# One 616-column exponential for two score steps in batches 0 and 1, with the maxima added by VectorE, and new orders on four engines

## What was changed

In batches 0 and 1 ScalarE no longer reads the scores. VectorE adds the negated maxima to the 308 columns of a step and writes the result to pr (shifted), and one exponential of 616 columns in place on pr serves two steps (wide_exps). A half of ps_s is free after VectorE's addition (a_sub) instead of after the exponentials (a_exp); turn_p waits for a_wide. Batches 2 and 3 keep their four exponentials a step. The lists of all four engines are put in new orders, over the whole kernel; the diff is cut to the functions and to the orders of the attention of batches 0 and 1.

```diff
@@ PE
             def scores(b, s):
...
                 if b > 0 or s > 1:
-                    pe.wait_ge(a_exp, NSTEP * b + s - 1)
+                    pe.wait_ge(*scores_free(b, s))
...
             def turn_p(b, t, c):
-                pe.wait_ge(a_exp, NSTEP * b + 2 * KD * t + (2 if c == 0 else 4))
+                if b < LATE:
+                    pe.wait_ge(a_wide, TPB * KD * b + KD * t + (1 if c == 0 else KD))
+                else:
+                    pe.wait_ge(a_exp, NSTEP * (b - LATE) + 2 * KD * t + (2 if c == 0 else 4))
...
+        def scores_free(b, s):
+            n = NSTEP * b + s - 1
+            return (a_sub, n) if n <= NSTEP * LATE else (a_exp, n - NSTEP * LATE)
@@ ScalarE (exps is now called for batches 2 and 3 only)
+            def wide_exps(b, t, m):
+                act.wait_ge(a_sub, NSTEP * b + 2 * KD * t + 2 * (m + 1))
+                nc.scalar.activation(pr[:, t, m], pr[:, t, m], ACT.Exp).then_inc(a_wide, 1)
@@ VectorE
             def maxima(b, s):
                 dve.wait_ge(a_s, NSTEP * b + s + 1)
-                if b > 0:
-                    dve.wait_ge(a_exp, NSTEP * (b - 1) + s + 1)
+                if b > LATE:
+                    dve.wait_ge(a_exp, NSTEP * (b - 1 - LATE) + s + 1)
...
+            def shifted(b, s):
+                t, m, h = s // (2 * KD), s // 2 % KD, s % 2
+                dve.wait_ge(a_mx, NSTEP * b + s + 1)
+                if b > 0:
+                    dve.wait_ge(a_pTp, TPB * 3 * (b - 1) + 3 * (t + 1))
+                V.tensor_tensor(pr[:, t, m, h * HALF:(h + 1) * HALF].rearrange("p (j k) -> p j k", j=HPS),
+                                ps_s[:, s % 2, 0:HALF].rearrange("p (j k) -> p j k", j=HPS),
+                                mx[:, s].unsqueeze(2).broadcast_to([P, HPS, LK]), ALU.add).then_inc(a_sub, 1)
@@ PE, the order from scores(0, 0) to the start of the first gate_up
-            values(1); scores(0, 0); scores(0, 1); keys(1, 0); bias_through_wo(); scores(0, 2); scores(0, 3)
-            turn_x(1); turn_p(0, 0, 0); keys(1, 1); scores(0, 4); turn_p(0, 0, 1); scores(0, 5); turn_p(0, 0, 2)
-            queries(1); scores(0, 6); scores(0, 7); attend(0, 0); scores(1, 0); turn_p(0, 1, 0); scores(1, 1)
-            turn_p(0, 1, 1); turn_p(0, 1, 2); attend(0, 1); keys(1, 2); scores(1, 2); turn_o(0); scores(1, 3)
-            out_proj(0); scores(1, 4); turn_p(1, 0, 0); scores(1, 5); turn_p(1, 0, 1); keys(1, 3); turn_p(1, 0, 2)
-            scores(1, 6); turn_p(1, 1, 0); scores(1, 7); turn_x2(0); attend(1, 0); route(0); gate_up(0, 0)
+            values(1); scores(0, 0); scores(0, 1); keys(1, 0); bias_through_wo(); scores(0, 2); keys(1, 1)
+            scores(0, 3); scores(0, 4); turn_p(0, 0, 0); turn_x(1); scores(0, 5); turn_p(0, 0, 1); scores(0, 6)
+            turn_p(0, 0, 2); queries(1); scores(0, 7); keys(1, 2); turn_p(0, 1, 0); attend(0, 0); keys(1, 3)
+            turn_p(0, 1, 1); turn_p(0, 1, 2); scores(1, 0); scores(1, 1); attend(0, 1); scores(1, 2); scores(1, 3)
+            turn_o(0); scores(1, 4); out_proj(0); scores(1, 5); turn_p(1, 0, 0); turn_p(1, 0, 1); scores(1, 6)
+            turn_p(1, 0, 2); turn_p(1, 1, 0); scores(1, 7); turn_x2(0); attend(1, 0); route(0); gate_up(0, 0)
@@ ScalarE, the order up to the first gate_tanh
-            norm(0); keys_hi(0, 0); gains_tanh(); keys_hi(0, 1); keys_hi(0, 2); keys_hi(0, 3); queries_hi(0, 0)
-            queries_hi(0, 1); values_out(0); queries_hi(0, 2); values_out(1); queries_hi(0, 3); exps(0, 0)
...
-            bias_gained_out(); queries_hi(1, 2); queries_hi(1, 3); exps(1, 0); weights_hi(1); exps(1, 1)
-            attended_out(0); wr_hi(); keys_hi(1, 1); exps(1, 2); exps(1, 3); keys_hi(1, 2); probs_out(1, 0)
-            exps(1, 4); exps(1, 5); norm2(0); exps(1, 6); x2_hi(0); keys_hi(1, 3); weights_hi(2); norm(2)
-            weights_hi(3); route_exp(0); exps(1, 7); gate_tanh(0, 0); probs_out(1, 1); coefs_out(0); gate_tanh(0, 1)
+            norm(0); keys_hi(0, 0); keys_hi(0, 1); keys_hi(0, 2); queries_hi(0, 0); keys_hi(0, 3); queries_hi(0, 1)
+            values_out(0); values_out(1); wr_hi(); queries_hi(0, 2); queries_hi(0, 3); keys_hi(1, 0); weights_hi(0)
+            gains_tanh(); wide_exps(0, 0, 0); norm(1); wide_exps(0, 0, 1); probs_out(0, 0); wide_exps(0, 1, 0)
+            queries_hi(1, 0); keys_hi(1, 1); probs_out(0, 1); wide_exps(0, 1, 1); queries_hi(1, 1); weights_hi(1)
+            bias_gained_out(); queries_hi(1, 2); values_late(2, 0); queries_hi(1, 3); weights_hi(2); attended_out(0)
+            keys_hi(1, 2); values_late(2, 1); wide_exps(1, 0, 0); keys_hi(1, 3); wide_exps(1, 0, 1); probs_out(1, 0)
+            wide_exps(1, 1, 0); norm2(0); x2_hi(0); norm(2); probs_out(1, 1); route_exp(0); wide_exps(1, 1, 1)
+            gate_tanh(0, 0); coefs_out(0); weights_hi(3); gate_tanh(0, 1); hidden_hi(0, 0); weights_hi(4)
@@ GpSimd, the order up to the first weighted
-            values_zero(); inv_std1(0); keys_spread(0, 0); keys_spread(0, 1); inv_std1(1); keys_spread(0, 2)
-            keys_spread(0, 3); keys_spread(1, 0); keys_spread(1, 1); keys_spread(1, 2); keys_spread(1, 3); biased(0)
-            weights_lo(1); wr_lo(); inv_std1(2); inv_std2(0); keys_spread(2, 0); keys_spread(2, 1); weights_lo(2)
-            weights_lo(3); biased(1); weights_lo(4); weights_lo(5); hidden_lo(0, 0); gate(0, 3); hidden_lo(0, 1)
+            inv_std1(0); values_zero(); keys_spread(0, 0); keys_spread(0, 1); keys_spread(0, 2); keys_spread(0, 3)
+            inv_std1(1); keys_spread(1, 0); keys_spread(1, 1); keys_spread(1, 2); biased(0); keys_spread(1, 3)
+            weights_lo(1); wr_lo(); weights_lo(2); inv_std2(0); keys_spread(2, 0); biased(1); inv_std1(2)
+            keys_spread(2, 1); keys_spread(2, 2); weights_lo(3); hidden_lo(0, 0); keys_spread(2, 3); weights_lo(4)
+            hidden_lo(0, 1); gate(0, 3); weighted(0, 2); inv_std1(3); hidden_lo(0, 2); weighted(0, 3); inv_std2(1)
+            weighted(0, 4); hidden_lo(0, 3); weighted(0, 5); hidden_lo(0, 4); gate(0, 6); weights_lo(5)
...
```

More of the change, by code:

```diff
@@ L221, in build @@
         (a_stat, a_mv, a_eps, a_rstd, a_xh, a_xTp, a_xT, a_q, a_qhi, a_qlo,
-         a_k, a_khi, a_klo, a_kbd, a_v, a_vn, a_s, a_mx, a_exp, a_rden, a_pTp, a_pT_c0, a_pT_c1, a_pT_c2,
+         a_k, a_khi, a_klo, a_kbd, a_v, a_vn, a_s, a_mx, a_sub, a_wide, a_exp, a_rden, a_pTp, a_pT_c0, a_pT_c1, a_pT_c2,
          a_o, a_on, a_oTp, a_oT, a_y, a_xb, a_x1) = sems(
             "a_stat a_mv a_eps a_rstd a_xh a_xTp a_xT a_q a_qhi a_qlo "
-            "a_k a_khi a_klo a_kbd a_v a_vn a_s a_mx a_exp a_rden a_pTp a_pT_c0 a_pT_c1 a_pT_c2 "
+            "a_k a_khi a_klo a_kbd a_v a_vn a_s a_mx a_sub a_wide a_exp a_rden a_pTp a_pT_c0 a_pT_c1 a_pT_c2 "
             "a_o a_on a_oTp a_oT a_y a_xb a_x1")
@@ L578, in pair_gate @@
                     pe.wait_ge(f_xTlo, B)
-                    pe.wait_ge(a_exp, NSTEP * B)
+                    pe.wait_ge(a_exp, NSTEP * (B - LATE))
                 elif m == 1:
@@ L609, in pair_down @@
                     last.then_inc(p_y, 1)
-            keep_warm(62); keys(0, 0); keys(0, 1); turn_x(0); keys(0, 2); keys(0, 3); queries(0); values(0)
-            values(1); scores(0, 0); scores(0, 1); keys(1, 0); bias_through_wo(); scores(0, 2); scores(0, 3)
-            turn_x(1); turn_p(0, 0, 0); keys(1, 1); scores(0, 4); turn_p(0, 0, 1); scores(0, 5); turn_p(0, 0, 2)
-            queries(1); scores(0, 6); scores(0, 7); attend(0, 0); scores(1, 0); turn_p(0, 1, 0); scores(1, 1)
-            turn_p(0, 1, 1); turn_p(0, 1, 2); attend(0, 1); keys(1, 2); scores(1, 2); turn_o(0); scores(1, 3)
@@ L621, in _ @@
[L621 to L635, removed]
@@ L636, in _ @@
-            pair_down(7, 2); pair_down(7, 3); pair_down(8, 2); pair_down(9, 2); pair_down(8, 3); pair_down(9, 3)
+            keep_warm(62); keys(0, 0); turn_x(0); keys(0, 1); keys(0, 2); keys(0, 3); queries(0); values(0)
+            values(1); scores(0, 0); scores(0, 1); keys(1, 0); bias_through_wo(); scores(0, 2); keys(1, 1)
+            scores(0, 3); scores(0, 4); turn_p(0, 0, 0); turn_x(1); scores(0, 5); turn_p(0, 0, 1); scores(0, 6)
+            turn_p(0, 0, 2); queries(1); scores(0, 7); keys(1, 2); turn_p(0, 1, 0); attend(0, 0); keys(1, 3)
@@ new lines, in _ @@
+            turn_p(0, 1, 1); turn_p(0, 1, 2); scores(1, 0); scores(1, 1); attend(0, 1); scores(1, 2); scores(1, 3)
+            turn_o(0); scores(1, 4); out_proj(0); scores(1, 5); turn_p(1, 0, 0); turn_p(1, 0, 1); scores(1, 6)
+            turn_p(1, 0, 2); turn_p(1, 1, 0); scores(1, 7); turn_x2(0); attend(1, 0); route(0); gate_up(0, 0)
+            gate_up(0, 1); turn_coefs(0); turn_p(1, 1, 1); turn_p(1, 1, 2); turn_x(2); gate_up(0, 2); queries(2)
+            attend(1, 1); scores(2, 0); gate_up(0, 3); down(0, 0); turn_o(1); scores(2, 1); scores(2, 2)
@@ new lines, in _ @@
+            gate_up(0, 4); out_proj(1); scores(2, 3); gate_up(0, 5); gate_up(0, 6); turn_p(2, 0, 0); down(0, 1)
```

(101 more changed lines are left out.)

25 lines of the change are left out of this document (removed).

## The computation

```python
def layernorm(x):                      # over the last axis, eps 1e-5
    return (x - mean(x)) / sqrt(var(x) + 1e-5)

def attention(q, k, v):                # 16 heads of 16; q: 256 rows, k, v: 77 rows of 128
    qh = heads(q @ Wq + bq); kh = heads(k @ Wk + bk); vh = heads(v @ Wv + bv)
    attn = softmax(einsum('bhqd,bhkd->bhqk', qh, kh) / 4, axis=-1)
    return concat(einsum('bhqk,bhkd->bhqd', attn, vh)) @ Wo + bo

def ffn(x):                            # 8 experts of width 128, top 2 of a softmax router,
    shared = (silu(x @ shared_gate) * (x @ shared_up)) @ shared_down   # and a shared one of 256
    coef = top2(softmax(x @ router))   # zero for the other six
    return shared + sum(coef[e] * ((silu(x @ gate[e]) * (x @ up[e])) @ down[e]) for e in range(8))

x = x + tanh(g_xattn) * attention(layernorm(x), ctx, ctx)   # x: 32 batches x 256 x 256, ctx: 32 x 77 x 128
x = x + tanh(g_ffn) * ffn(layernorm(x))
```

## Baseline

| | |
|---|---|
| time, median of 3 runs | 171.82 us (171.79 to 172.59) |
| profiled execution, its own time | 172.65 us |
| its span, slowest core | 170.9 us (cores 169.3 to 170.9) |
| mean granted TensorE clock, cores 0 to 7 | 0.99, 0.99, 0.99, 0.998, 0.999, 1.0, 1.0, 1.0 |
| busy: TensorE | 157.6 us, 92% |
| busy: ScalarE | 103.5 us, 61% |
| busy: VectorE | 101.3 us, 59% |
| busy: GpSimd | 98.1 us, 57% |
| chain that ended last | TensorE 44%, ScalarE 20%, GpSimd 13%, issue 9%, VectorE 6%, DMA issue of SyncE 5% |

### Profiler output for the unedited kernel

The page is one execution under the profiler, slowest core; times in us unless marked ns, Lnnn a source line. Parts: engine busy times, 40 slices in busy tenths (PEclk is TensorE's granted clock), DMA queues, the critical chain, the costliest instruction groups (busy, mean ns, idle before and its releaser), DMA issues.

```text
span 170.9 us, 3450 instructions; the slowest of 8 cores (169.3 to 170.9 us)
## 1 busy us (share of the span) xinstructions
PE 157.6 (92%) x1114; PEld 142.2 (83%) x1114; DVE 101.3 (59%) x295; ACT 103.5 (61%) x344; POOL 98.1 (57%) x121
## 2 busy tenths in 40 slices
PE   7696988896999998989989999999899999999993
PEld 7574977785999998979978899879888888998892
DVE  2197466679866684465685375767275429541753
ACT  3349678998998489964989499713712245121510
POOL 8567081488999989956774318708810185813200
PEclk9999699999999999999999999999999999999999
DMA  6781129990007000004301000000603500000003
GB/s 124 214 257 26 33 44 248 289 331 19 0 2 244 8 2 0 4 2 144 107 2 61 0 4 0 0 4 4 211 35 94 215 6 0 0 0 4 0 0 123
DMA packets 5809, 12.22 MB, mean 72 GB/s; under 512 B 832, under 2 KB 2976, under 8 KB 5280
## 3 DMA queue, kind: packets, MB, share of 16 engines
...
## 4 chain that ended last, share of the span: by engine, by line
PE 44%; ACT 20%; POOL 13%; issue 9%; DVE 6%; SPq 5%; DMA 1%; DVEq 0%; ACTq 0%; POOLq 0%
ACT pr L700 9%; PE ps_s L570 8%; PE ps_gu L570 8%; SPq L286 5%; PE ps_d L559 3%; POOL wd L1172 3%; PE ps_gu L537 3%; PE ps_c L467 3%; POOL vbd L1123 2%; PE ps_a L604 2%; PE ps_b L604 2%; PE ps_d L604 2%; ACT vn_room L674 2%; PE ps_c L604 2%; POOL wu L1172 2%
## 5 line engine op out<-in xcount | busy, mean ns | idle before, releaser
L700 ACT ACTIVATE pr<-ps_s,mx 128x77 f32<-128x77 f32 x128 | 35.4, 341 | 6.8 <-DVE mx L880 6.6
L1161 POOL TENSOR_TENSOR pr<-pr,ffn_whole 128x256 f32<-128x256 f32 x16 | 13.2, 853 | 21.2 <-DMA ffn_whole<-coef_scratch 11.5
L1133 POOL TENSOR_TENSOR kbd<-kt,consts 128x616 fp32r<-128x616 f32 x16 | 20.9, 1319 | 7.3 <-PE ps_s L411 4.9
L1167 POOL TENSOR_TENSOR h<-hf,h 128x256 fp32r<-128x256 f32 x20 | 14.7, 736 | 11.2 <-ACT h L771 11.1
L880 DVE TENSOR_REDUCE mx<-ps_s 128x4 f32<-128x308 f32 x32 | 14.9, 471 | 10.3 <-PE ps_s L411 10.2
L537 PE MATMUL ps_gu<-x2T,wg 128*128 128x256 f32 x120 | 18.9, 293 | 0.0
L411 PE MATMUL ps_s<-kbd,qs 128*128 128x308 f32 x64 | 16.6, 351 | 2.2 <-ACT pr L700 1.1
L1150 POOL TENSOR_TENSOR hf<-hf,ffn_whole 128x256 f32<-128x256 f32 x16 | 11.9, 746 | 9.9 <-DVE hf L1005 9.9
L537 PE MATMUL ps_gu<-x2T,wu 128*128 128x256 f32 x120 | 17.5, 281 | 0.0
L559 PE MATMUL ps_d<-wd,h 128*128 128x256 f32 x120 | 17.0, 286 | 0.0
L537 PEld LDWEIGHTS ps_gu<-x2T,wg 128*128 128x128 f32 x120 | 16.0, 189 | 0.2
...
## 6 DMA issues: line engine op xcount, KB each, us to landing
...
```

The costliest lines, as they stand in the source:

```text
L700: last = nc.scalar.activation(pr[:, t, m, at:at + LK], ps_s[:, s % 2, j * LK:(j + 1) * LK], ACT.Exp, bias=mx[:, s, j:j + 1], accum_out=total)
L1133: G.tensor_tensor(kbd[:, :, g].rearrange("p n (j k) -> p n j k", j=HG), kt[:, b, :, g].unsqueeze(2).broadcast_to([P, 2, HG, LK]), key_mask ...
L1161: last = G.tensor_tensor(v[:, n], v[:, n], coef_rows[order[n]][:, m], ALU.mult)
L1167: G.tensor_tensor(h2[:, n_ch % HBUF, 1], hf[:, n_ch % HBUF], f32(h2[:, n_ch % HBUF, 0]), ALU.subtract).then_inc(f_hlo, 1)
```

## Measured

Run time went up by 1.5%.

| | before | after |
|---|---|---|
| time, median | 171.87 us (171.79 to 172.59) | 174.65 us (173.87 to 175.06) |
| ratio | | 1.0147, 95% interval 1.0102 to 1.0192 |
| profiled execution, its own time | 172.65 us | 174.77 us |
| spans of the eight cores | 169.3 to 170.9 us | 165.4 to 173.0 us |
| slowest core: busy TensorE, ScalarE, VectorE, GpSimd | 157.6, 103.5, 101.3, 98.1 us | 159.9, 95.1, 109.2, 95.8 us |

A forecast was written before the change was run, and what follows sets the result against it. The prediction took TensorE as the bound, with only 5.0 us idle between 10 and 50 us to win back; 40% of it, 2.0 us, gave 171.8 - 2.0 = 169.8 us, range 167.6 to 172.3.

The forecast's parts named there:

- idle for 5.0 us: TensorE between 10 and 50 us, attention of batches 0 and 1: busy 34.96 us, so only the idle 5.0 us can come back.
- shorter holds of the score banks: Attention of batches 0 and 1: a step holds its half of ps_s 0.94 us instead of 0.47 + 1.36; gain 2.0 us.
- the start on the inputs, stays: Start of the kernel: TensorE's wait on the inputs was to stay as it was, with no gain counted.
- have nothing to fill but TensorE's last microseconds: New orders outside the attention of batches 0 and 1: only TensorE's last microseconds left to fill, no gain counted.
- forecast 470: VectorE, batches 0 and 1: 16 additions of 308 columns, about 0.47 us each like the maxima, 7.5 us together.
- forecast 680: ScalarE, batches 0 and 1: 8 wide exponentials, about 0.68 us each, 5.4 us together.
- forecast 43: VectorE from 10 to 60 us: busy 35.5 us before, 43 of 50 with the additions.
- ScalarE was to lose about 16 us: ScalarE, batches 0 and 1: 64 exponentials removed, 64 x 0.341 = 21.8 us, against 5.4 us for the wide ones.
- The case for the other side: VectorE late with queued evictions, or GpSimd still pacing the experts; TensorE waits as long or longer, 172.8 us; slower 0.17.

## Afterwards

### Why the prediction was wrong

The forecast was 169.8 us, from 167.6 to 172.3, by this sum: the attention of batches 0 and 1 leaves TensorE idle for 5.0 us, shorter holds of the score banks give back 2.0 us of it, and neither the start nor the new orders elsewhere change anything. The kernel took 174.65 us, against 171.87 before.

- **The main cause.** Two moves at the start of the new orders collide. GpSimd's memset of vbd (4.63 us) went behind the first inverse deviation, to 6.1 to 10.7 us. VectorE's two copies of constants went ahead of its copy of xT, which TensorE's first queries need. On cores where the constants land so late that one of the copies is not done when the memset begins, that copy lasts until the memset ends; on the slowest core it took 4.07 us instead of 0.29, TensorE idled 3.12 us, and its granted clock fell. With the memset alone put back first the kernel took 171.05 us instead of 174.65. With nothing but the new start in the kernel before, it took 176.10 instead of 171.96. Both directions agree: the start costs 3.6 to 4.1 us and turns the sign.
- **The step that failed** is what the sum put at nothing: that "the start on the inputs, stays", and that the new orders elsewhere "have nothing to fill but TensorE's last microseconds". The start did not stay, it cost 3.6 us. The step asked only where orders could win. I read the list between the first scores and the first expert step, and not the first seven steps of each list, where both moves stand. A row of the kernel before pointed there: on its core 6 the copy of ones, begun while GpSimd multiplied the keys, took 1.23 us, and without such a neighbour it takes 0.20 to 0.22.

```profile
8.70 2.51 POOL L1133 TENSOR_TENSOR kbd<-kt,consts 128x616 fp32r<-128x616 f32 x2 [1.89 <-DVE kt L865]
```

```profile
10.05 1.23 DVE L1043 COPY vn_room<-consts 112x64 f32<-112x64 f32 x1
```

- **Copies that wait, and copies that do not.** On core 4 of the kernel after, the copy of xT from PSUM took 0.69 us from 7.94 us on, in the middle of the memset; the copies from SBUF to SBUF waited. A copy of xT that took 2.24 to 2.78 us on other cores was queued behind one of them. The Trainium skill, page "SBUF — State Buffer", section "Who interferes with whom", says that a VectorE operation in a 2-port mode and a GpSimd operation share one port pair, and that whoever is first holds it for its whole instruction. The trace agrees that one waits for the whole of the other: the blocked copy ended 0.14 us after the memset. In which mode the copies ran no row shows, and on who is first the recorded starts do not agree: with the new start in the kernel before, copies that began at 5.97 and 5.87 us, 0.03 and 0.11 us ahead of the memset, waited too (4.81 and 4.82 us), and the memset took its 4.63 us each time.
- **The clock added to the wait.** Behind the idle 3.12 us the first queries step took 3.78 us, 1.99 at the full clock. One execution of the changed kernel parts the two: of the two cores without the collision one kept its clock and took 165.4 us (the other, which lost clock after 30 us, 167.0), the one that waited 2.91 us and kept its clock 168.5, and the four that waited 2.87 to 3.12 us and lost it 170.7 to 173.0. So by these cores the wait is worth 3.1 us, and the clock 2.2 to 4.5 more; the core of 173.0 us lost clock a second time, 0.83 from 40 to 50 us. With 30 small products in the gap, and the copy as late as ever, the kernel took 172.13 us, 2.5 less than 174.65. The sum had priced no stretch of TensorE by the clock that it would be granted.
- **What the changed functions cost: mostly as forecast, but for ScalarE's saving.** Additions took 472 ns each (forecast 470), wide exponentials 716 ns (forecast 680), and VectorE was busy for 42.2 us from 10 to 60 us on an undisturbed core (forecast 43). ScalarE was to lose about 16 us; it lost 8.4, from 103.5 to 95.1. The forecast took 64 times the mean length of 0.341 us, but these exponentials overlap: the same row has all 128 busy for 35.4 us, 0.277 each, and the 64 that are left are busy for 19.9. The forecast time did not rest on this term.
- **The gain came from elsewhere, and 169.55 near 169.8 is luck.** With the memset first, and ScalarE's rounding of an expert matrix (wu) moved behind the queries of batch 1, the kernel took 169.55 us. Without the second move it took 171.05 (0.9947 of the kernel before beside it, and 0.9844 with it), since ScalarE waited up to 1.78 us for that matrix with queries behind it in its list. The forecast put the gain on shorter holds of the score banks in the attention of batches 0 and 1. There was none there. TensorE was idle for 4.9 us between 10 and 50 us on core 5 of the kernel before and for 4.8 us on core 3 of the kernel with the memset first. Its waits for a free half of ps_s were 1.2 us and 1.3 us, its longest wait for pT rose from 1.1 to 1.7 us, and the first gate_up, which has the same TensorE steps ahead of it in both lists, begins 0.65 us later. Yet core 3 of the latter took 166.2 us against 169.3. Both kept a full clock up to 140 us. The first gate_up of the two, before first:

```profile
43.60 0.95 PE L537 MATMUL ps_gu<-x2T,wg 128*128 128x256 f32 x6
```

```profile
44.25 0.96 PE L545 MATMUL ps_gu<-x2T,wg 128*128 128x256 f32 x6
```

And TensorE from 60 to 140 us (window, length, busy and count, PEclk, DMA share, GB/s), before first:

```profile
60.00:140.00 80.00, 77.25 (x556) 1.00 0.14 48
```

```profile
60.00:140.00 80.00, 79.89 (x581) 1.00 0.13 48
```

TensorE was idle there for 2.75 us before and for 0.11 us now: 2.6 of the 3.1 us are gained among the experts and the attention of batches 2 and 3, whose functions did not change, and where the forecast had seen hardly any gaps. With the additions in the old orders the gaps there stay (77.3 us busy). So it is the new orders that the sum put at nothing which bring the gain.

- **The case for the other side.** The additions and wide exponentials in the old orders took 176.55 us, 4.6 us more than the kernel before: each addition delayed a remainder or an eviction, up to a wait of 3.2 us for pT. This is the strongest case that I had named for the other side (VectorE late with what is queued behind it, 172.8 us). Its mechanism showed in that kernel, with a larger price, and a part of it in the changed one, by the wait of 1.7 us for pT. But it is not what made the changed kernel slow: with the memset moved the same additions ran at 0.9947 of the time before.

Whether the new orders would bring the same or more with the old exponentials was not measured, as that kernel was not tried; that the lighter load of ScalarE helps them is possible and not shown.
